# More weight chunks before the first attention, and one layer-norm tile per head pair

### What is the reference?

```
xn = layernorm(x)                          # x: 4 x 8192 x 1024, f32
# attention over every 4th token of each 2048-token segment: 512 tokens, 16 heads of 64, causal
qkv = xn[:, :, 0::4] @ w_in.T + b_in
o   = softmax(mask(q @ k.T / 8)) @ v
attn = o @ w_out.T + b_out                 # placed at those tokens, zero elsewhere
# mixture of experts on every token: 8 experts of width 128, 6 of them kept, and a shared one of 256
shared = (silu(xn @ ws1) * (xn @ ws2)) @ ws3
w      = top-6 of softmax(xn @ wr), normalised
routed = sum_e w_e * ((silu(xn @ w1_e) * (xn @ w2_e)) @ w3_e)
out = x + attn + shared + routed
```

### What does the change do?

After each of the first four passes of the first segment's attention three weight items are emitted instead of two, and 16 items instead of 10 stand before the first LN tile. After every pass of both segments at most one LN tile is transposed and one normalised, instead of two of each (the defaults of `ln_pump` are 1 and 1).

```diff
                 pend_av = (hp, cmk_e, cmk_o)
                 if seg == 0:
-                    wpump(2)
-                ln_pump(maxtr=2, maxpre=2)
+                    wpump(3 if hp < 4 else 2)
+                ln_pump()
...
-        wensure(10)
+        wensure(16)
         ensure_group(0, 0)
         attention(0)
         wensure(len(witems))
```

### Where does the old version spend its time?

The page is one execution under the profiler, slowest core; times in us unless marked ns, Lnnn a source line. Parts: engine busy times, 40 slices in busy tenths (PEclk is TensorE's granted clock), DMA queues, the critical chain, the costliest instruction groups (busy, mean ns, idle before and its releaser), DMA issues.

```text
span 975.9 us, 12130 instructions; the slowest of 8 cores (959.9 to 975.9 us)
## 1 busy us (share of the span) xinstructions
PE 746.3 (76%) x4192; PEld 338.2 (35%) x4192; DVE 272.9 (28%) x594; ACT 270.9 (28%) x464; POOL 94.1 (10%) x127
## 2 busy tenths in 40 slices
PE   2184567864999699768958977888999689599984
PEld 1132242443434233323423333334434234244432
DVE  3414431232240153045034033123230261232120
ACT  0234312220101252163144254232111452321111
POOL 4100112201001100200200200000001001001102
PEclk9996668765989988979978987777999799798988
DMA  6906448774004410810730730000005304502507
GB/s 108 172 23 108 65 61 92 85 110 65 1 1 96 120 44 13 197 50 1 160 98 1 162 98 1 1 2 1 1 12 119 108 22 85 131 1 44 130 3 171
DMA packets 48842, 67.40 MB, mean 69 GB/s; under 512 B 20880, under 2 KB 22928, under 8 KB 48784
## 3 DMA queue, kind: packets, MB, share of 16 engines
q0 software_dynamic: 34960, 33.06, 24.6%
q1 hardware_dynamic: 13824, 33.56, 10.3%
HBM read 66.11 MB, written 16.78 MB: 85 GB/s over the span
## 4 chain that ended last, share of the span: by engine, by line
PE 57%; DMA 16%; ACT 10%; DVE 8%; issue 7%; POOL 0%; DVEq 0%; ACTq 0%; SPq 0%; POOLq 0%
PE pA L821 9%; PE pB L821 8%; PE pQ L874 6%; PE pK L874 6%; DMA WinNat<-x 5%; PE pA L742 4%; PE pA L433 4%; DMA XF<-x 3%; PE pB L742 3%; PE pA L449 3%; DVE st_s L316 3%; DMA WinNat<-w_in 2%; PE ptT L211 2%; PE pA L473 2%; DMA out<-WinNat 2%
## 5 line engine op out<-in xcount | busy, mean ns | idle before, releaser
L821 PE MATMUL pA<-XN,W 128*128 128x512 bf16 x512 | 126.4, 404 | 58.2 <-ACT s1e L835 58.2
L821 PE MATMUL pB<-XN,W 128*128 128x512 bf16 x512 | 115.7, 379 | 0.0
L821 PEld LDWEIGHTS pA<-XN,W 128*128 128x128 bf16 x512 | 50.8, 103 | 124.4 <-issue 76.5
L897 POOL DMA_DIRECT2D osb<-x x32 | 27.2, 850 | 618.9 <-ACT osb L892 615.2
L211 PE MATMUL ptT<-ident,WinNat 128*128 128x128 bf16 x256 | 30.3, 302 | 54.9 <-DMA WinNat<-w_in 25.7
L821 PEld LDWEIGHTS pB<-XN,W 128*128 128x128 bf16 x512 | 50.1, 98 | 60.4
L874 PE MATMUL pQ<-W,HP 128*128 128x512 bf16 x256 | 63.9, 395 | 0.0
L874 PE MATMUL pK<-W,HP 128*128 128x512 bf16 x256 | 60.5, 379 | 0.0
L835 ACT ACTIVATE s1e<-pA 128x1024 bf16<-128x1024 f32 x32 | 32.8, 1024 | 86.0 <-PE pA L821 85.8
L316 DVE TENSOR_REDUCE st_s<-XF 128x1 f32<-128x1024 f32 x32 | 38.7, 1211 | 59.4 <-DMA XF<-x 59.4
L318 ACT ACTIVATE xn_tm<-XF 128x1024 bf16<-128x1024 f32 x32 | 33.7, 1053 | 72.0 <-DMA XF<-x 63.1
(11 more groups left out here) (146 smaller groups left out, 930.4 us busy)
## 6 DMA issues: line engine op xcount, KB each, us to landing
XF<-x SPq DMA_DIRECT2D x32, 512.0 KB, 4.3
osb<-x POOLq DMA_DIRECT2D x32, 256.0 KB, 4.4
out<-osb SPq DMA_DIRECT2D x32, 256.0 KB, 4.9
WinNat<-x POOLq DMA_DIRECT2D x32, 256.0 KB, 5.5
out<-WinNat SPq DMA_DIRECT2D x32, 256.0 KB, 3.2
WinNat<-w_in POOLq DMA_DIRECT2D x24, 256.0 KB, 4.4
W<-w POOLq DMA_DIRECT2D x16, 256.0 KB, 7.2
W<-w POOLq DMA_DIRECT2D x1, 2048.0 KB, 21.4
```

The costliest lines, as they stand in the source:

```text
L821: ins = t.matmul(bview[bn], Wx[:, e, ci, :], XN[:, rb, ci, :], start=(ci == 0), stop=(ci == CI - 1))
L897: em("gpsimd", lambda g, seg=seg, r=r, q=q, Hh=Hh, dst=dst: g.dma_start(out=dst, in_=xv[seg, r, q][:, 512 * Hh:512 * (Hh + 1)], accum_op=A ...
```

### How long did it take before?

| | before |
|---|---|
| median of two runs | 974.56 us (972.21 to 976.92) |
| the profiled execution's own time | 977.53 us |
| its span, slowest core (core 0) | 975.9 us |
| spans of the eight cores | 959.9 to 975.9 us |
| mean granted TensorE clock, core 0 | 0.858 |
| TensorE busy | 746.3 us, 76% of the span |
| VectorE busy / ScalarE busy | 272.9 us / 270.9 us, 28% each |
| chain of waits, TensorE / DMA / ScalarE / VectorE / issue | 57% / 16% / 10% / 8% / 7% |
| of it, DMA `WinNat<-w_in` | 2% |
| a chunk of w_in, issue to landing | median 4.4 us |

### What happened to the run time?

New time over old: 0.9959, so close to no change.

The changed kernel takes 973.67 us (median of 29 runs) where the kernel before takes 977.6 us (28 runs). The ratio is 0.9959, with a 95% interval from 0.9946 to 0.9972: faster by 0.41%, or 4.0 us. That is small, and clear of zero. Some executions of these kernels run in a slower state, in which the cores of one die show a lower clock; the ratios compare the others alone, which leaves two runs of six for the kernel with LN ahead of the six items (the other four took 989 to 996 us), and its stages are those of its undisturbed cores 0 to 3.

What follows compares the result with a forecast made beforehand. TensorE was taken to set the end over most of the span, but to wait for weight chunks and LN tiles where the change acts. The sum was 974.6 + 19 - 13 - 6 = 974.6 us; predicted 975, range 960 to 989.

Steps and rivals of the forecast that it cites:

- the first part: Span start to the end of the first attention: start-up loses 19 us, the first attention gets back about 13.
- The second attention: Second attention, no chunks: one LN tile a pass should hide almost wholly, minus 6 us over three passes.
- The start: Before the first Q: 16 weight items instead of 10 delay LN to near 50 us, first Q near 72: 19 us lost.
- the first attention's term: First attention, all passes together: gets back about 13 us.
- the first: Pass 0 of the first attention: Q no longer waits for chunk transposes behind LN on VectorE, minus 6 us.
- the second: Pass 1 of the first attention: same relief of Q, one LN tile hidden under Q and K, minus 8 us.
- the fourth, with the V batch: Second V batch in the first attention: loses one exposed DMA round and two transposes, minus 8 us.
- The third: Pass 2 of the first attention: now waits for chunk 22 itself, no gain.
- The fifth and sixth: Passes 4 and 5 of the first attention: receive LN tiles that stood earlier, ahead of chunk transposes, plus 9 us.

### Why was the prediction off?

**The cause.** The 4 us come from the second attention. There a pass prepared one layer-norm tile instead of two, so that ScalarE was through with it when K's matmul ended; the stage fell from 116.1 to 110.7 us. Half of that is TensorE waiting less, half the same matmuls done in 89.7 instead of 92.4 us of busy time, at a granted clock of 0.84 instead of 0.81. Made alone in the kernel before, this one edit took the time from 977.1 to 972.2 us (ratio 0.9953, the full change's is 0.9959). The full change with two tiles put back in that attention alone took 978.0 us (ratio 1.0017), no better than before. Everything else cancels within what was measured: the first Q matmul, with which the first attention begins, comes 21.4 us later, and the first attention is 22.7 us shorter.

**The outcome.** No change was forecast, at 975 us, and the kernel got faster by 0.41%, from 977.6 to 973.7 us. The time is inside the range of 960 to 989 us, but the gain is clear of noise, and the forecast had the sum at exactly zero: the first part, up to the end of the first attention, was to lose 6 us and eat up the 6 that the second attention gains. Measured, the first part is about even.

**The second attention was right.** A gain of 6 us was forecast and 5.4 measured, by the mechanism named: one tile hides under Q and K. The forecast spread it over three passes; 3.4 us of it lie in the second pass. It did not speak of the clock.

**The start was right in kind and 2 us short.** Forecast was a first Q 19 us later, since the layer-norm tiles stand behind four chunks, and these behind the shared weights and experts; measured were 21.4. TensorE waited 15.0 us for chunk 1 and 4.8 for chunk 2, LN began at 53 us instead of the forecast 50, and its tiles took 22 us where 21 were forecast. With LN put ahead of the six added items the first Q came at 61.4 us instead of 74.4 and the ratio was 0.9814. So some 13 of the 21 us were the place of LN in the order, and not transfers that TensorE had to have before it could go on.

**The step that failed is the first attention's term, mis-sized.** It was put at 13 us gained and measured 22.7. By passes: the first was forecast at 6 us less and gave 6.6; the second at 8 and gave 9.3; the fourth, with the V batch, at 8 and gave 9.0. The third was forecast as "no gain" and gave 4.0: the forecast saw the new wait for a third chunk (4.4 us in the trace), but not that the old wait, in which chunk transposes stood 8.2 us for a copy that VectorE ran only after two LN tiles, ends in the same pass. The fifth and sixth were forecast to lose 9 us together and lost 7.3. With 1.0 us from the last two, which were not forecast, these misses add up to nearly 10 us in one direction. In the third pass of the kernel before, core 0, the old wait stands here:

```profile
121.83 1.86 PE L211 MATMUL ptT<-ident,WinNat 128*128 128x128 bf16 x16 [8.16 <-DVE OFM L616]
```

Some 3 us of the misses may be the clock, which the forecast left out: TensorE was busy for 110.5 us in this stage instead of 117.5, of which the transposes of the four chunks that moved to the start are 4, while the granted clock rose from 0.71 to 0.74. No run takes the clock apart from the waits.

**That the time came out within 1.4 us of 975 is in part luck.** The forecast started from 974.6 us, the median of two runs of the kernel before, where 28 runs give 977.6. The stages of the profiled executions, 21.4 lost against 22.7 and 5.4 gained, make 6.7 us less and their spans 6.9, where the medians fell by only 3.9: the profiled execution of the changed kernel, 970.6 us, was one of its faster ones.

**The parts, each alone.** One tile a pass in both attentions, without the weight items, gave ratio 0.9931 (0.9908 to 0.9954), at least as good as the full change (0.9946 to 0.9972): 5.4 us in the second attention and 2.5 in the first. The weight items alone gave 1.0022: 21.8 us lost at the start, 19.6 regained. The two changes add up to 0.9953, near the 0.9959 of both together, so the parts hardly help each other. Three items instead of two after the first passes gave nothing (0.9956 without): 7 us went from one pass into the next.

**What stays open.** The first part of the span, up to the first router matmul, ended 1.3 us sooner in the profiled runs, with a scatter of over 6 us between cores, and the kernel with the second attention put back was 0.17% slower with an interval from -0.13% to +0.47%. Whether the trade in the first part gains or loses a microsecond is not settled.

### What carries over to other kernels?

Work from another stage that is slipped into a loop costs next to nothing only while one portion of it is shorter than the engine time that it stands beside; here one LN tile of 4.1 us fits under a Q and K pair of 5.5 to 6.0 us, and the second stood on the path. A prefetch that is emitted ahead of independent work, on engines that run in order, makes that work wait for its transfers: put the work first and the use of the loaded data behind it. Here the prefetch as first placed brought nothing (ratio 1.0022 by itself), and its place behind LN took the full change from 0.9959 to 0.9814. And where a change moves a wait, count in the sum both the wait that is new and the one that leaves the same pass.

### What did the runs show of the hardware?

A load waits for what stands ahead of it in its queue. In the chain of waits of the full change, core 3, chunk 1 (256 KB) is landed 16.42 us after its issue, right behind the router and shared weights (16 KB and three loads of 512 KB), and chunk 2 5.14 us after its own.

```profile
26.49 16.42 DMA WinNat<-w_in
...
44.82 5.14 DMA WinNat<-w_in
```

Between 26 and 53 us of that kernel the DMA engines moved 132 GB/s. At this rate the 1.85 MB up to the end of chunk 1 take some 14 us (an estimate from these rows), so most of the 16 us are the bytes ahead.

Short rows add to it. From 26 to 53 us, with weights alone, the DMA engines were busier (share 1.12 at 132 GB/s) than from 53 to 76 us, when LN's x tiles, two chunks and two expert loads ran (0.74 at 141 GB/s). The Trainium skill, page DMA: Bandwidth & Descriptors, section Why small descriptors are slow, says that every packet carries a fixed overhead, which weighs most where descriptors are short. The trace agrees: on the GpSimd queue of core 3 packets of 256 B took 41 ns in the median and packets of 2,048 B 178 ns, eight times the bytes in 4.3 times the time. What share of the 16 us is due to it was not measured.

TensorE does not pass a waiting transpose to get at a matmul whose data are ready. In the full change, core 3, the transposes of chunk 22 stood 4.36 us for their transfer until 125.98 us; the Q matmul behind them needs chunks 3 and 11, whose copies VectorE ended at 107.7 us, and a tile of PSUM that ScalarE had left at 119.7, and began only at 128.38. The Trainium skill, page TensorE: Matmul & The Clock Gate, section Step-by-step: what each phase is for, says that matmuls stay in program order and only weight loads are pulled ahead; the trace agrees. The run with LN put ahead of the chunks shows what the order is worth at the start, 13 us.

The mean granted clock of the whole span rose on all cores, from 0.857 to 0.867 before to 0.871 to 0.880 after, and this is no measure of the gain: the kernel with the weight part alone shows as much (0.871 to 0.879) and was no faster than before (ratio 1.0022). A mean over the span counts nearly idle time like any other. In both kernels the stretch before the first Q, where the windows give the full level of 2.4 GHz (1.00) to an engine that is busy 5 us of 27, is 21 us longer, and the first attention, which stood at 0.71, is some 20 us shorter and at 0.73 to 0.74.
